# Batch 0's stacking transfers issued from two engines, and three copies of VectorE placed behind maxima

**Profiler page.** One profiled execution on the slowest core, in us unless ns is written; L12 is line 12 of the kernel. 1 busy time (PEld: TensorE's weight loads), 2 busy tenths in 40 slices (PEclk: granted clock), 3 DMA queues, 4 the chain that ended last, 5 costly groups with the idle time before them and its releaser, 6 DMA issues.

```text
span 214.7 us, 4496 instructions; the slowest of 8 cores (211.8 to 214.7 us)
## 1 busy us (share of the span) xinstructions
PE 185.2 (86%) x1670; PEld 160.8 (75%) x1670; DVE 156.9 (73%) x285; ACT 128.7 (60%) x222; POOL 95.8 (45%) x98
## 2 busy tenths in 40 slices
PE   2282598789999979998999898799998999999993
PEld 1272576585598957897998787798887998889893
DVE  2889999999489998746599866886285765544662
ACT  4699878696799657982626723275562544562420
POOL 6520050400421316867766784684873073625320
PEclk9998579997699999999999999999999999999999
DMA  6890456004651301299600575301660403300011
GB/s 129 172 355 22 83 97 104 15 6 68 105 98 27 102 2 50 62 320 297 258 0 10 90 180 108 112 0 30 150 108 16 76 12 108 109 0 3 0 49 49
DMA packets 10744, 19.22 MB, mean 89 GB/s; under 512 B 2372, under 2 KB 4068, under 8 KB 10724
## 3 DMA queue, kind: packets, MB, share of 16 engines
q1 hardware_dynamic: 10724, 18.94, 36.1%
HBM read 12.04 MB, written 0.54 MB: 59 GB/s over the span
## 4 chain that ended last, share of the span: by engine, by line
PE 47%; DVE 20%; issue 6%; SPq 5%; DMA 3%; ACT 1%; DVEq 0%
DVE mx L960 6%; PE gu L566 5%; DVE values L861 5%; PE gu L568 5%; PE gu L567 5%; SPq L485 4%; PE pv L667 4%; PE acc L566 3%; PE acc L567 3%; PE acc L568 3%; DMA stk<-split 3%; PE paira L641 2%; PE pairb L641 2%; DVE th L1002 2%; PE pv L670 2%
## 5 line engine op out<-in xcount | busy, mean ns | idle before, releaser
L861 DVE COPY_PREDICATED values<-bits,values 128x1024 f32<-128x1024 uint16 (+1 forms) x28 | 39.0, 1421 | 0.7
L566 PE MATMUL gu<-xT,wG 128*128 128x256 f32 x112 | 32.9, 294 | 0.4 <-DVE hb L1009 0.4
L568 PE MATMUL gu<-xT,wG 128*128 128x256 f32 x112 | 31.6, 282 | 0.0
L567 PE MATMUL gu<-xT,wG 128*128 128x256 f32 x112 | 31.6, 282 | 0.0
L1045 POOL TENSOR_TENSOR hs<-hb,hs 128x256 fp32r<-128x256 f32 (+1 forms) x18 | 16.5, 918 | 31.3 <-ACT hs L837 31.3
L828 ACT ACTIVATE th<-gu 128x256 f32<-128x256 f32 (+1 forms) x40 | 15.3, 383 | 20.4 <-PE gu L568 20.3
L1073 POOL TENSOR_TENSOR hb<-hb,combB 128x256 f32<-128x256 f32 x22 | 16.5, 755 | 22.9 <-DVE hb L1009 19.0
L837 ACT CAST hs<-hb 128x256 fp32r<-128x256 f32 (+1 forms) x40 | 16.0, 408 | 17.8 <-POOL hb L1073 12.3
L1002 DVE SCALAR_TENSOR_TENSOR th<-th,gu 128x256 f32<-128x256 f32 (+1 forms) x40 | 16.5, 413 | 10.8 <-ACT th L828 10.8
L566 PEld LDWEIGHTS gu<-xT,wG 128*128 128x128 f32 x112 | 21.1, 188 | 1.5 <-DVE hb L1009 1.0
L1032 POOL TENSOR_TENSOR wA<-values,wA 128x1024 fp32r<-128x1024 f32 (+1 forms) x3 | 7.4, 2455 | 32.3 <-ACT wA L770 31.4
(11 more groups left out here) (199 smaller groups left out, 546.8 us busy)
## 6 DMA issues: line engine op xcount, KB each, us to landing
stk<-split SPq DMA_DIRECT2D x96, 64.0 KB, 2.3
rawG<-w_lin SPq DMA_DIRECT2D x7, 512.0 KB, 9.2
rawA<-w_lin SPq DMA_DIRECT2D x8, 256.0 KB, 4.3
combB<-comb_kept SPq DMA_DIRECT2D x4, 512.0 KB, 4.1
rawQ<-w_lin SPq DMA_DIRECT2D x1, 776.0 KB, 10.5
idx<-idx SPq DMA_DIRECT2D x3, 256.0 KB, 8.8
xt<-x_in SPq DMA_DIRECT2D x2, 256.0 KB, 4.6
rawB<-w_lin SPq DMA_DIRECT2D x1, 512.0 KB, 8.3
```

The costliest lines, as they stand in the source:

```text
L566: pe.matmul(out, lhs(0), rhs(0), start=start, stop=False, **more)
L567: pe.matmul(out, lhs(0), rhs(1), start=False, stop=False, **more)
L568: return pe.matmul(out, lhs(1), rhs(0), start=False, stop=stop, **more)
L861: dve.copy_predicated(value_of(r, kept), bit_of(r, bit), value_of(r, other)).then_inc(select_done, 1)
```

**Timings so far.**

- time, median of 3 runs: 217.11 us (215.44 to 218.08)
- time of the profiled execution: 216.43 us
- its span, slowest core (5): 214.7 us
- spans of all cores: 211.8 to 214.7 us
- mean granted TensorE clock: 0.959 (core 5), 0.983 (core 0)
- TensorE busy with matmuls: 185.2 us (86%)
- VectorE busy: 156.9 us (73%)
- ScalarE busy: 128.7 us (60%)
- GpSimd busy: 95.8 us (45%)
- the stacking transfers (96 of 64 KB), issue to landing: 2.3 us median

**Task.**

```python
# x is (16, 256, 256) float32
xn = _layernorm(x)
x = x + attn0(xn, W_qkv, W_proj) + ffn0(xn)      # ffn0: w = lut[idx]; silu(xn@gate.T) * (xn@up.T) @ down.T
xn = _layernorm(x)
x = x + attn1(xn, Wq, Wk, Wv, Wo) + moe(xn)      # 16 heads of 16, causal softmax; top 2 of 8 experts
```

**Change tried.** Of the six stacking transfers of each group in run 0, SyncE issues the first three (`r2 = 0`), and GpSimd the other three (`r2 = 1`), which count on semaphores of their own. GpSimd's order gets four steps STK:0:0 to STK:0:3: two ahead of WLO:0 and two behind it. Readers of `stk` wait for both counters. In the order of VectorE SELECT:1:4, SELECT:1:5 and SELECT:1:6 stand further back: MAX:0:3 now comes ahead of SELECT:1:4, MAX:0:4 and MAX:0:5 ahead of SELECT:1:5, MAX:0:6 and MAX:0:7 ahead of SELECT:1:6. The orders of the other engines are as they were.

```diff
--- before.py
+++ after.py
@@ -154,8 +154,8 @@
     "dve": """
         BIT:0:0 DIFF BIT:0:1 BIT:0:2 LNS:0 BIT:0:3 LNS:1 LNN:0 SELECT:0:0 SELECT:0:1 LO:qk0 X:0 BIT:1:0 SELECT:0:2
         SELECT:0:3 SELECT:0:4 SELECT:0:5 QK:0 SELECT:0:6 LO:v0 BIT:1:1 LNN:1 SELECT:1:0 SELECT:1:1 X:1 BIT:1:2
-        BIT:1:3 SELECT:1:2 BIT:2:0 SELECT:1:3 MAX:0:0 MAX:0:1 MAX:0:2 SELECT:1:4 SELECT:1:5 MAX:0:3 SELECT:1:6
-        MAX:0:4 MAX:0:5 MAX:0:6 MAX:0:7 BIT:2:1 SELECT:2:0 BIT:2:2 BIT:2:3 SELECT:2:1 SELECT:2:2 QK:1 SELECT:2:3
+        BIT:1:3 SELECT:1:2 BIT:2:0 SELECT:1:3 MAX:0:0 MAX:0:1 MAX:0:2 MAX:0:3 SELECT:1:4 MAX:0:4 MAX:0:5
+        SELECT:1:5 MAX:0:6 MAX:0:7 SELECT:1:6 BIT:2:1 SELECT:2:0 BIT:2:2 BIT:2:3 SELECT:2:1 SELECT:2:2 QK:1 SELECT:2:3
         SELECT:2:4 BIT:3:0 SELECT:2:5 SELECT:2:6 BIT:3:1 LO:wo0 G:0:0 G:0:1 MAX:1:0 MAX:1:1 G:0:2 MAX:1:2 MAX:1:3
         SELECT:3:0 SELECT:3:1 G:0:3 BIT:3:2 BIT:3:3 MAX:1:4 MAX:1:5 SELECT:3:2 G:1:0 SELECT:3:3 MAX:1:6 MAX:1:7
         SELECT:3:4 G:1:1 SELECT:3:5 SELECT:3:6 TR:0 YP:0 G:1:2 OT:0 G:1:3 LO:qkv1 G:0:4 G:0:5 YP:1 YA:0 YF:0 LNS:2
@@ -167,7 +167,7 @@
         G:3:12 H:3:11 TR:3 YA:2 OT:3 H:3:12 G:3:13 YA:3 H:3:13 YF:3
     """,
     "pool": """
-        LNS:0 LNS:1 WLO:0 WLO:1 WLO:2 H:0:0 H:0:1 H:0:2 H:0:3 H:1:0 H:1:1 WLO:3 LO:dn1_0 H:1:2 H:1:3 H:0:4 H:0:5
+        LNS:0 LNS:1 STK:0:0 STK:0:1 WLO:0 STK:0:2 STK:0:3 WLO:1 WLO:2 H:0:0 H:0:1 H:0:2 H:0:3 H:1:0 H:1:1 WLO:3 LO:dn1_0 H:1:2 H:1:3 H:0:4 H:0:5
         LO:gu1_0 LO:gu1_2 LNS:2 LO:gu1_5 H:1:4 H:1:5 LO:gu1_1 ROT:2 H:2:0 LNS:3 H:2:1 LO:dn1_3 H:2:2 LO:gu1_3
         LO:dn1_1 LO:gu1_4 G:2:3 G:2:4 G:2:5 LO:dn1_2 G:2:6 LO:dn1_4 ROT:3 ST:2:0 G:2:7 G:2:8 ST:2:1 ST:2:2 ST:2:3
         LO:gu1_6 G:2:9 G:2:10 ST:2:4 ST:2:5 G:2:11 ST:2:6 LO:dn1_5 G:2:12 LO:dn1_6 ST:2:7 G:2:13 H:3:0 ST:3:0 LO:wo1
@@ -355,6 +355,7 @@
         x_hi, qk_hi, qk_lo = sem("x_hi"), sem("qk_hi"), sem("qk_lo")
         rope_sin, rope_sum = sem("rope_sin"), sem("rope_sum")
         stk_loaded = [sem(f"stk_loaded{n}") for n in range(4)]
+        stk_by_pool = [sem(f"stk_by_pool{n}") for n in range(4)]
         nm_loaded, masked = [sem(f"nm_loaded{n}") for n in range(2)], sem("masked")
         pv_done, pv_out, den_done, o_hi = sem("pv_done"), sem("pv_out"), sem("den_done"), sem("o_hi")
         gu_ready, tanh_done, gate_done, hid_done = sem("gu_ready"), sem("tanh_done"), sem("gate_done"), sem("hid_done")
@@ -407,7 +408,9 @@
 
             if r >= 0:
                 for n in range(4):
-                    eng.wait_ge(stk_loaded[n], 96 * (r + 1))
+                    eng.wait_ge(stk_loaded[n], 96 * r + 48)
+                    if r == 0:
+                        eng.wait_ge(stk_by_pool[n], 48)
 
         def piece_ready(eng, name):
             e = LO_BY[name]
@@ -474,17 +477,17 @@
         comb_kept = nc.dram_tensor("comb_kept", (B, NE, S), F32, kind="Internal").ap()
         block = ctx.enter_context(nc.Block())
 
+        def stack_rows(eng, r, jj, halves):
+            for r2 in halves:
+                p0 = 32 * jj + 16 * r2
+
+                for c, parts in enumerate((slice(1, 3), slice(0, 3, 2), slice(1, 4, 2))):
+                    q0 = 64 * r2 + 16 * c
+                    eng.dma_start(stkf[q0:q0 + 16, :, 2 * jj:2 * jj + 2, :], split[p0:p0 + 16, parts, :, :])\
+                        .then_inc(stk_by_pool[jj] if r == 0 and r2 else stk_loaded[jj], 16)
+
         @block.sync
         def _(sp):
-            def stack_rows(jj):
-                for r2 in range(2):
-                    p0 = 32 * jj + 16 * r2
-
-                    for c, parts in enumerate((slice(1, 3), slice(0, 3, 2), slice(1, 4, 2))):
-                        q0 = 64 * r2 + 16 * c
-                        sp.dma_start(stkf[q0:q0 + 16, :, 2 * jj:2 * jj + 2, :], split[p0:p0 + 16, parts, :, :])\
-                            .then_inc(stk_loaded[jj], 16)
-
             def region_free(name):
 
                 if name.startswith("gu1"):
@@ -533,7 +536,7 @@
                             sp.wait_ge(ones_set, 2)
                     if r > 0:
                         unit_filled(sp, ("ST", r - 1, 2 * j + 1))
-                    stack_rows(j)
+                    stack_rows(sp, r, j, range(2) if r else range(1))
                 elif kind == "KEEP":
                     unit_read(sp, ("CT", r, None))
                     sp.dma_start(comb_kept[r - B].rearrange("e (k p) -> k e p", p=P), comb_rows[:, :])\
@@ -609,7 +612,9 @@
 
                     banks_free(pe, s)
                     if j % 2 == 0:
-                        pe.wait_ge(stk_loaded[j // 2], 96 * (r + 1))
+                        pe.wait_ge(stk_loaded[j // 2], 96 * r + 48)
+                        if r == 0:
+                            pe.wait_ge(stk_by_pool[j // 2], 48)
                     for blk, at, keys in ((1, P, S), (0, 0, P)):
                         for r2 in range(2):
                             rows = slice(64 * r2, 64 * r2 + 48)
@@ -1026,7 +1031,13 @@
 
             for kind, r, j in ORDER["pool"]:
                 s = (kind, r, j)
-                if kind == "WLO":
+                if kind == "STK":
+                    if j == 0:
+                        unit_read(pool, ("QK", r, None))
+                        pool.wait_ge(ones_set, 2)
+                        alone(pool, pool_passed)
+                    stack_rows(pool, r, j, range(1, 2))
+                elif kind == "WLO":
                     pool.wait_ge(chunk_hi, r + 1)
                     for (lo, value), (hi, _) in zip(chunk_parts(r, 1), chunk_parts(r, 0)):
                         last = pool.tensor_tensor(lo, value, hi.bitcast(F32), ALU.subtract)
```

**Predicted.** The in-order queues of VectorE, ScalarE and TensorE feeding one another were taken as the bound around 20 to 48 us. A split 3.7 us late, less 0.7 us given back, made +3.0 us: 220.1 us, range 216.6 to 223.2 us.

**Effect.** The edit cost 2.3% of the run time.

The changed kernel took 222.13 us (median of 4 executions, 221.68 to 222.46); the kernel before took 217.6 us (median of 4, the three of the table before and one more, 215.44 to 218.11). The ratio is 1.0226 with a 95% interval of 1.0152 to 1.0301: slower, and by about 2%. The profiled execution took 222.0 us, with a span of 220.3 us on its slowest core (7) and 216.6 to 220.3 us on all cores; in the kernel before the spans were 214.7 us (core 5) and 211.8 to 214.7 us.

What follows compares the result with a forecast made beforehand.

Steps and rivals of the forecast that it cites:

- The issues are off the path: Stacking transfers: taking 12 of SyncE's 24 issues away gains nothing; GpSimd's last two groups land late, up to 1.5 us lost.
- The copy behind four maxima: VectorE: chunk 1's last copy ends at about 42.8 us instead of 38.22 us, behind 3.6 us of maxima and 1 us waiting.
- the wait for the third pair: VectorE's maxima of batch 0: about 1 us of waiting for the third pair, ahead of chunk 1's last copy.
- ScalarE holds TensorE: ScalarE's rounding awaits that copy, moving the negated maxima, which free batch 1's PSUM pair, from 41.30 to about 45.5 us.
- The split of batch 1 at 50.5 us: Split of batch 1's queries and keys: moves from 46.80 us to about 50.5 us, 3.7 us late.
- A give-back of 0.7 us in TensorE's later idle time: Behind batch 1's split: TensorE's later idle time gives back 0.7 of the 3.7 us, leaving +3.0 us.
- The rival: Later stages: maxima end earlier and TensorE's idle time takes up the whole delay, giving 217 us; no separate chance given.

**Why the prediction was right in its direction and 2 us short in its size.**

The main cause of the loss is the place of the last copy of chunk 1 in VectorE's order, behind four maxima. Placing the copies so, with all transfers left on SyncE, gave 222.4 us beside 216.98 us before (ratio 1.0204, where the whole change has 1.0226); the GpSimd issues alone gave 216.18 us; and with the whole change but the last copy ahead of the last four maxima again the kernel took 217.88 us beside 216.83 us. In means over the eight cores, the late copy holds ScalarE, and through it TensorE, so that TensorE's product of batch 1's queries and keys begins 4.5 us late (46.65 us instead of 42.20 us) and then takes 1.4 us longer, at half the clock; the split behind it (their writing in high and low parts) comes 5.7 us late, and the span is 5.7 us longer.

- **The issues are off the path: right.** The forecast was that moving 12 of 24 issues gains nothing, as the fifth maximum's product was held by other work of TensorE, and that GpSimd's last six would land late. They did: the product waited 0.96 us and started at 36.59 us instead of 35.32 us. Alone, this changed the time by a factor of 0.9971 (0.9939 to 1.0002), since VectorE, in its old order, was inside a copy meanwhile. In the new order it added about 0.1 us at most (11.99 us from the first maximum to the last copy, and 11.89 us with all transfers on SyncE).
- **The copy behind four maxima: right, 1.1 us too small.** Forecast to end at 42.8 us, it ended at 43.9 us (38.2 us before). The four maxima cost 3.6 us as forecast; the wait for the third pair was put at 1 us and was 1.45 us, the fourth maximum waited 0.29 us, and the core read here (7, the slowest; before, core 5) ran 0.4 us behind that one from the start (its stacking began at 21.65 us, not 21.25 us).
- **ScalarE holds TensorE: right.** The forecast was that the rounding waits for the copy and holds the negated maxima behind it. ScalarE idled 6.25 us, rounded, and reached them at 46.54 us (forecast 45.5 us, before 41.30 us); TensorE idled 3.61 us for that.
- **The split of batch 1 at 50.5 us: the step that was mis-sized.** It came at 53.42 us on core 7. The sum took the product of batch 1 to be as long as on the core it was read from, 3.0 us at a granted clock of 1.00. With the change it ran at 0.50 and took 5.5 us. The forecast also took for granted a clock that the kernel before did not always have: on three of its eight cores this product took 4.5 to 4.6 us already. So over the eight cores the term that is missing is 1.4 us (5.1 us instead of 3.6 us). With 40 idle products put in TensorE's gap the same product on core 0 ran at 1.00, and the split came at 51.03 us, close to the forecast. The Trainium skill, "TensorE: Matmul & The Clock Gate", section "HAM oscillation — how this bites in real kernels", describes waits between groups of products after which the next group starts throttled. The traces agree in that all eight cores began the product at half the clock; but on core 7 the clock had fallen at about 42.2 us, 1 us before the wait of 3.61 us began; between 40.3 us and the fall TensorE had done one transpose of 0.33 us, waiting for VectorE otherwise.
- **A give-back of 0.7 us in TensorE's later idle time: wrong, a small term.** On the slowest core of each kernel the part behind the split took 1.0 us less (166.9 us against 167.9 us), which looks like it, but the core of the kernel before had lost time there by itself: its clock was at 0.50 from 50.5 to 57.3 us. Over all eight cores that part took 165.8 us with the change and 165.7 us before: nothing was given back. The rival, that the later stages take up the whole delay, is wrong by the same number.

The sum on the two slowest cores is then: batch 1's product began 4.5 us late (46.84 us against 42.29 us), took 2.5 us longer, and 0.4 us of slack between its end and the split was used up: the split 6.6 us late, and with 1.0 us less behind it 5.6 us between the two spans. Over all eight cores: 4.5 us late, 1.4 us longer, 0.2 us of slack, nothing given back, 5.7 us. The measured 222.13 us lay inside 216.6 to 223.2 us, 2 us above the point forecast; 0.5 us of that is the kernel before, which took 217.6 us where the forecast started from 217.1 us. Against the forecast the late copy made 1.0 us more (46.54 us instead of 45.5 us at the negated maxima), the product 2.4 us more, and 1.0 us of the delay was absorbed between the negated maxima and the split where the forecast had 0.5 us. The missing clock term is the largest of these, and the outcome fell inside by the width of the range, 6.6 us, rather than by the sum. The ratio of 1.0226 lies at the 2% border, its interval on both sides.

One reading of the cause was too narrow. ScalarE's order looked like the only link, but with its copies of the negated maxima placed ahead of the rounding, the kernel took 223.36 us. VectorE's masks of chunk 2 stand behind the same last copy, and two of them took 2.93 us instead of 0.75 us beside GpSimd's subtraction; the split then came at 51.73 us on a core whose VectorE was busy without a break, TensorE idled 2.67 us for it, and on some cores the clock then fell for the densest stretch of scores. With idle products in TensorE's second gap, ahead of the scores, the median span of a core fell from 220.25 us to 217.4 us (218.75 us with the change as it was), but the time only to 221.85 us, because single cores still fell. What makes the clock fall for long on one core and briefly or not at all on another, after the same idle time, stays open. In the kernel before it fell on core 5 at 50.5 us although TensorE had been busy for 3.7 of the 4.5 us ahead of that.

**What to carry to other kernels.**

Before an instruction is moved back in one engine's order, look for who waits for it and what stands behind that waiter in its own queue: here a 1.3 us copy, moved behind 3.6 us of maxima, held 0.25 us of ScalarE's work that a third engine needed. Price the wait of TensorE that follows with what comes behind it at half the clock, and look at every core for it: on the slowest core the product behind the waits took 2.5 us more, over all cores 1.4 us more, as three of eight had run it at half the clock before the change too. Compare all cores with all cores: the two slowest ones suggested 1.0 us given back that was not there. And judge a transfer's wait by who needs its result next: 1 us of waiting for DMA was free in the old order, as VectorE was in a copy meanwhile, and the new order was as slow with it as without it.

**What the runs showed that was not expected.**

**A mask of VectorE stretched by GpSimd.** In the kernel before, the longest of VectorE's 16 mask operations took 494 ns. With the change one took 2.58 us, while GpSimd subtracted chunk 1. VectorE's rows of the timeline from 43.9 to 49 us (core 7) and GpSimd's beside them:

```profile
44.00 0.43 DVE L858 TENSOR_SCALAR bits<-idx 128x1024 uint16<-128x1024 uint16 x1
...
45.71 2.92 DVE L858 TENSOR_SCALAR bits<-idx 128x1024 uint16<-128x1024 uint16 x2
```

```profile
45.06 2.95 POOL L1043 TENSOR_TENSOR wC<-values,wC 128x1024 fp32r<-128x1024 f32 x1 [9.20 <-ACT wC L775]
```

The two masks end at 48.63 us, the second of 0.43 us behind the first, which so ends at 48.3 us, just after GpSimd's subtraction (48.01 us); the pair shows 2.91 or 2.92 us on all eight cores (0.74 to 0.77 us before). The Trainium skill, "SBUF — State Buffer", section "Who interferes with whom", says that VectorE in a two-port mode and GpSimd take one pair of ports as an exclusive lock, so that the one which starts second stands still until the first is done. The trace agrees in the order and the end of the two; that the mask runs in such a mode, no run here shows by itself. In the changed kernel it cost nothing more, as VectorE then idled 2.37 us ahead of the split; with the negated maxima put ahead of the rounding on ScalarE it lay in VectorE's unbroken stretch and made 2.2 of the split's 4.8 us of delay on core 3.

**Issue and landing.** GpSimd issued a stacking transfer in 504 ns (SyncE 585 ns), but with both engines at it the median from issue to landing of these 24 rose from 2.3 to 2.9 us: the same bytes moved, each issue shorter and its landing later.
